# A graph layer on one core: adds two tiles apart, more reordered chunks, and a planned order of x loads

**Profiler page.** How to read it: one execution, slowest core, us unless ns; L and a number is a source line. 1 busy time by engine, 2 the same in 40 slices (tenths; PEclk the granted TensorE clock), 3 DMA queues, 4 the chain that set the end, 5 groups by cost and what they waited for, 6 DMA issues and landing times.

```text
span 891.5 us, 17119 instructions
## 1 busy us (share of the span) xinstructions
PE 727.1 (82%) x5202; PEld 632.5 (71%) x5202; DVE 630.0 (71%) x2032; ACT 528.4 (59%) x988; POOL 601.6 (67%) x450
## 2 busy tenths in 40 slices
PE   1474999999999999999998297739875799789885
PEld 1133877888787777778777296739775699789885
DVE  8995778778787787877666085418564488769875
ACT  2443466656666665665654185518564488679874
POOL 7777777777776778888768877777724454545540
PEclk9998899999999999999999698869898799989998
DMA  6898999998337765555784799999999999999998
GB/s 167 280 356 293 394 409 372 363 355 333 95 54 166 149 124 67 82 71 77 168 228 67 201 333 360 357 347 331 359 348 382 364 410 418 418 417 419 420 420 332
DMA packets 105754, 251.95 MB, mean 283 GB/s; under 512 B 22314, under 2 KB 52121, under 8 KB 99438
## 3 DMA queue, kind: packets, MB, share of 16 engines
q1 hardware_dynamic: 71214, 225.74, 67.0%
q0 software_dynamic: 34496, 25.72, 18.5%
HBM read 133.53 MB, written 117.87 MB: 282 GB/s over the span
## 4 chain that ended last, share of the span: by engine, by line
PE 38%; DMA 25%; ACT 12%; POOL 9%; issue 6%; DVE 6%; SPq 3%; ACTq 1%; DVEq 0%; POOLq 0%
PE bank L715 14%; DMA agg<-rows_io,agg_idx 10%; DMA edge_sb<-agg 9%; POOL agg L550 9%; PE bank L752 5%; PE bank L856 5%; DMA rows_io<-in_x_dram 4%; ACT work_sb L625 4%; PE bank L764 4%; DVE rows_io L1145 3%; ACT work_sb L599 3%; PE bank L702 3%; PE ps_mask L715 2%; ACT work_sb L603 2%; PE bank L708 2%
## 5 line engine op out<-in xcount | busy, mean ns | idle before, releaser
L550 POOL DMA_INDIRECT agg<-rows_io,agg_idx x196 | 304.6, 1554 | 87.7 <-issue 48.3
L1218 DVE SCALAR_TENSOR_TENSOR act<-act,bank 128x512 f32<-128x512 f32 x196 | 134.8, 688 | 139.3 <-ACT act L678 136.0
L536 POOL DMA_INDIRECT rows_io<-in_x_dram,dst_idx x196 | 190.4, 972 | 61.3 <-issue 59.4
L673 ACT ACTIVATE act<-bank,ln 128x512 f32<-128x512 f32 x196 | 134.8, 688 | 134.8 <-PE bank L856 132.3
L856 PE MATMUL bank<-ident,edge_sb 128*128 128x128 f32 x784 | 125.7, 286 | 84.0 <-DMA edge_sb<-agg 84.0
L715 PE MATMUL bank<-wo,act 128*128 128x128 f32 x1176 | 161.9, 283 | 0.2 <-DVE act L1218 0.2
L715 PEld LDWEIGHTS bank<-wo,act 128*128 128x128 f32 x1176 | 156.8, 200 | 4.4 <-issue 0.4
L856 PEld LDWEIGHTS bank<-ident,edge_sb 128*128 128x128 f32 x784 | 96.7, 148 | 88.6 <-DMA edge_sb<-agg 66.4
L678 ACT ACTIVATE act<-act,half 128x512 f32<-128x512 f32 x196 | 139.5, 712 | 0.0
L561 POOL TENSOR_TENSOR rows_io<-rows_io,bo_rows 128x1024 f32<-128x1024 f32 x29 | 68.6, 2370 | 97.4 <-DMA rows_io<-in_x_dram 97.3
L741 PE MATMUL bank<-work_sb 128*128 128x512 f32 (+3 forms) x392 | 115.7, 438 | 0.4 <-DVE work_sb L1046 0.4
(11 more groups left out here) (164 smaller groups left out, 1170.5 us busy)
## 6 DMA issues: line engine op xcount, KB each, us to landing
agg<-clear_sb SPq DMA_DIRECT2D x49, 1024.0 KB
edge_sb<-agg SPq DMA_DIRECT2D x98, 512.0 KB, 14.6
rows_io<-in_x_dram SPq DMA_DIRECT2D x62, 512.0 KB, 11.2
out_dram<-rows_io SPq DMA_DIRECT2D x62, 512.0 KB, 13.5
edge_sb<-src_padded SPq DMA_DIRECT2D x49, 256.0 KB, 4.3
clear_sb<-in_x_dram SPq DMA_DIRECT2D x21, 512.0 KB, 13.3
out_dram<-clear_sb SPq DMA_DIRECT2D x21, 512.0 KB, 12.2
work_sb<-in_x_dram SPq DMA_DIRECT2D x12, 512.0 KB, 9.4
```

Of the source, the lines that this page charges most:

```text
L536: gp.indirect_dma_start(rows_io[:, t * D : (t + 1) * D], None, x[:, :], bass.IndirectOffsetOnAxis(dst_idx[:, t : t + 1], 0)).then_inc(gath ...
L550: gp.indirect_dma_start(agg[:, :], bass.IndirectOffsetOnAxis(agg_idx[:, t : t + 1], 0), rows_io[:, t * D : (t + 1) * D], None, compute_op= ...
L673: act.activation(act2[u % RING][:, :], ps_z2[u % RING][:, :], ACT.Exp, bias=ln2[:, :]).then_inc(exp2, 1)
L1218: dve.scalar_tensor_tensor(act2[k][:, :], act2[k][:, :], LOG_CAP, ps_z2[k][:, :], ALU.min, ALU.max).then_inc(act2_sb, 1)
```

**Timings so far.**

| | us |
|---|---|
| median of three runs | 890.29 (889.71 to 891.0) |
| profiled execution, its own time | 893.28 |
| profiled execution, span | 891.5 |
| TensorE busy | 727.1 (82%) |
| VectorE busy | 630.0 (71%) |
| GpSimd busy | 601.6 (67%) |
| ScalarE busy | 528.4 (59%) |

**Task.**

```python
h = relu(layernorm(x))                                   # 100000 x 128
W = ssp(edge_attr @ W_f1 + b_f1) @ W_f2 + b_f2           # 25000 x 128, ssp(t) = softplus(t) - log 2
msg = (h @ W_in2f)[dst] * W * edge_weight[:, None]
agg = segment_sum(msg, src, num_segments=100000)
out = x + ssp(agg @ W_o1 + b_o1) @ W_o2 + b_o2
```

**Change tried.** Seven things differ. Adds of chunks 0 to 27 wait for the add two tiles back (`DISTANCE` 3 to 2), so for these chunks one product with a matching mask hands rows on to the next chunk in place of three, and one broadcast of the last rows in place of two. 28 chunks are reordered instead of 24 (`NATURAL` 25 to 21), so the cuts come after 28, 35 and 42 chunks. The scratch of the preparation begins two chunks earlier and has three place tiles instead of four. Six more clears of `agg` are issued ahead of the loop. `plan_x` computes at build time which buffer each block of x goes to and beside which block its load is issued, with five blocks in the work area issued ahead at the end of the edge stage and one more pair; the loads are spread evenly from block 14 to block 84. It takes the place of `refills`, `fill_next` and the rule `m % XSLOTS`.

```diff
-CLEARS_FIRST = 18
+CLEARS_FIRST = 24
-NATURAL = 25
-DISTANCE = 3
+NATURAL = 21
+DISTANCE = 2
 FAR_FROM = 4 * GROUP
-SCRATCH = 21
-PLACES = 4
+SCRATCH = 19
+PLACES = 3
-X_MORE = XEARLY + XWORK
 X_FROM = 28
 XFIRST = 14
-LATE = BLOCKS - XSLOTS
-X_AHEAD = 2
+X_AHEAD = 1
+X_LAST = 84
...
+def plan_x():
+    slot_of, pair, spent = list(range(XEARLY + XFIRST)), XFIRST, 0
+    slot_of += [XEARLY + XROWS + k for k in range(XWORK)]
+    ahead = [(XEARLY + XFIRST + k, None, None) for k in range(XWORK)]
+    beside = []
+    while pair < XFIRST + X_AHEAD:
+        ahead.append((len(slot_of), pair, None))
+        slot_of.append(XEARLY + pair)
+        pair += 1
+    for m in range(BLOCKS):
+        if m <= EAGER:
+            goal, base = BLOCKS, len(slot_of)
+        else:
+            goal = min(BLOCKS, base + -(-(m - EAGER) * (BLOCKS - base) // (X_LAST - EAGER)))
+        now = []
+        while len(slot_of) < goal:
+            block = len(slot_of)
+            if pair < XROWS and m >= PAIR_BLOCKS * (pair - CUT_CHUNKS[0] // 2):
+                now.append((block, pair, None))
+                slot_of.append(XEARLY + pair)
+                pair += 1
+            elif spent <= m - 3:
+                now.append((block, None, spent))
+                slot_of.append(slot_of[spent])
+                spent += 1
+            else:
+                break
+        base = len(slot_of) if m <= EAGER else base
+        beside.append(now)
+    assert len(slot_of) == BLOCKS
+    return slot_of, ahead, beside
...
-        x_sb = x_early + x_rows[0:XFIRST] + x_work + x_rows[XFIRST:]
+        x_tiles = x_early + x_rows + x_work
+        x_slot, x_ahead, x_beside = plan_x()
+        x_sb = [x_tiles[k] for k in x_slot]
...
-            def load_x_over_rows(m, pair):
-                sp.wait_ge(sum_ps, 2 * pair + 3)
-                for j in range(TPC):
-                    sp.wait_ge(scattered[j], 16 * (2 * pair + 2))
-                load_x(m, m)
+            def load_x_after(m, pair, spent):
+                if pair is not None:
+                    sp.wait_ge(sum_ps, 2 * pair + 3)
+                    for j in range(TPC):
+                        sp.wait_ge(scattered[j], 16 * (2 * pair + 2))
+                if spent is not None:
+                    sp.wait_ge(stored[spent % FLIGHTS], 16 * (spent // FLIGHTS + 1))
+                load_x(m)
...
-            for _ in range(X_AHEAD):
-                fill_next()
+            for load in x_ahead:
+                load_x_after(*load)
...
-            def refills(m):
-                eager = max(0, min(m, EAGER) - 3)
-                return min(LATE, eager + max(0, m - EAGER) * (LATE - EAGER + 3) // (XSLOTS + LATE - EAGER - 14))
...
-                            while waiting:
-                                fill_next()
                             sp.wait_ge(agg_done, 1)
...
-                refill(min(refills(m), waiting[0] + FLIGHTS - XSLOTS) if waiting else refills(m))
-                if waiting and m >= PAIR_BLOCKS * (waiting[0] - X_MORE - CUT_CHUNKS[0] // 2):
-                    fill_next()
+                for load in x_beside[m]:
+                    load_x_after(*load)
```

More of the change, by code:

```diff
@@ L408, in _, with load_x @@
                     clear(zb)
-            def load_x(m, k):
+            def load_x(m):
                 if m >= FLIGHTS:
                     sp.wait_ge(x_in[m % FLIGHTS], 16 * (m // FLIGHTS))
-                sp.dma_start(x_sb[k], block_rows(x, m)).then_inc(x_in[m % FLIGHTS], 16)
+                sp.dma_start(x_sb[m], block_rows(x, m)).then_inc(x_in[m % FLIGHTS], 16)
             sp.wait_ge(s_moved, 16)
@@ L419, in _ @@
                 if X_FROM <= n < X_FROM + XEARLY:
-                    load_x(n - X_FROM, n - X_FROM)
+                    load_x(n - X_FROM)
                 if n > NATURAL:
@@ L426, in load_agg @@
                 sp.dma_start(agg_in_sb[k], block_rows(agg, m)).then_inc(agg_in[k], 16)
-            def load_x_over_rows(m, pair):
-                sp.wait_ge(sum_ps, 2 * pair + 3)
-                for j in range(TPC):
-                    sp.wait_ge(scattered[j], 16 * (2 * pair + 2))
-                load_x(m, m)
+            def load_x_after(m, pair, spent):
[6 more added lines that the diff above has]
+                load_x(m)
             for m in range(XEARLY, XEARLY + XFIRST):
-                load_x_over_rows(m, m - XEARLY)
+                load_x_after(m, m - XEARLY, None)
             sp.wait_ge(fT_sb, CHUNKS)
@@ L455, in store @@
                     sp.wait_ge(stored[m % FLIGHTS], 16 * (m // FLIGHTS))
-                sp.dma_start(block_rows(out, m)[new:P, :], x_sb[m % XSLOTS][new:P, :]).then_inc(stored[m % FLIGHTS], 16)
-            def refills(m):
-                eager = max(0, min(m, EAGER) - 3)
-                return min(LATE, eager + max(0, m - EAGER) * (LATE - EAGER + 3) // (XSLOTS + LATE - EAGER - 14))
[L462 to L469, removed]
+                sp.dma_start(block_rows(out, m)[new:P, :], x_sb[m][new:P, :]).then_inc(stored[m % FLIGHTS], 16)
+            sent, asked = 0, ASLOTS
             def low_final(k):
@@ L500, in _ @@
                     sent += 1
-                refill(min(refills(m), waiting[0] + FLIGHTS - XSLOTS) if waiting else refills(m))
-                if waiting and m >= PAIR_BLOCKS * (waiting[0] - X_MORE - CUT_CHUNKS[0] // 2):
-                    fill_next()
-            assert late == LATE
+                for load in x_beside[m]:
+                    load_x_after(*load)
             for m in range(sent, BLOCKS):
@@ L559, in _ @@
                 gp.wait_ge(x_in[m % FLIGHTS], 16 * (m // FLIGHTS + 1))
-                rows = x_sb[m % XSLOTS].rearrange("p (r d) -> p r d", d=D)
+                rows = x_sb[m].rearrange("p (r d) -> p r d", d=D)
                 gp.tensor_tensor(rows, rows, bo2_rows[:, :].rearrange("p (a d) -> p a d", a=1).to_broadcast([P, RPP, D]), ALU.add).then_inc(biased, 1)
@@ L1226, in add_rows @@
                 dve.wait_ge(o_ps, b + 1)
-                rows = x_sb[m % XSLOTS][:, k * CHUNK : (k + 1) * CHUNK]
+                rows = x_sb[m][:, k * CHUNK : (k + 1) * CHUNK]
                 dve.tensor_tensor(rows, ps_o[b % RING][:, :], rows, ALU.add).then_inc(added, 1)
```

**Outcome.** Slower: a run takes 3.9% more time than it did.

The changed kernel takes 925.44 us (median of four runs, 924.49 to 926.43) against 890.64 us for the kernel before in the same comparison: 1.0388 times as long, 95% interval 1.0365 to 1.0411. It is slower by 35 us.

A forecast was written before the change was run, and what follows sets the result against it. The prediction took adds to delay the first agg loads to near 525 us, with transfers bounding the output stage from there. It summed 890 + 14 (later start) + 4 (contended adds) - 12 (evener x loads) = 896 us, range 874 to 912.

The forecast's parts named there:

- The adds fall behind by 45 us: GpSimd add chain, two in flight: 1.3 us lost in each of 13 quiet chunks (17), 1 us for half of 56 others (28).
- The products that TensorE saves do not set the end: Edge stage on TensorE: dropped products save 18 us, four more chunks' placing costs 6; the output start waits for adds instead.
- The forecast end of the edge products, 478 us: Edge stage on TensorE: the edge products, done near 489 before, should end near 478.
- The output stage starts at 525 us: SyncE's first agg loads: expected near 525, 22 us later, with the adds losing 45 us.
- the credit: Start of the output stage: needing 28 chunks of adds lets it start 22 us earlier if the adds kept pace.
- A later start costs two thirds of its delay: Transfer-bound output stage: 7 MB slip behind the new start, 2 MB of x come earlier; 5 MB are 14 us more.
- the evener plan of x loads gives back 12 us: Loads of x: spreading them more evenly gives back about 12 us.
- the 4 us that the forecast put on twelve more adds: Adds beside the output stage: twelve more under contention cost about 4 us.
- The rival that was named: Late adds share one burst and lose only 20 us; output starts near 500, for 879 us; no separate chance given.

**Why the prediction was wrong.**

The prediction was 896 us with a range of 874 to 912; the kernel takes 925.4, outside it, although the direction that was held likelier came true.

The main cause of the slowdown is that each add of chunks 0 to 27 waits for the one two tiles back in place of three. Set back to three tiles in the changed kernel, with all else kept, the time is 886.9 us, so this one part costs 38.5 us, more than the whole loss; put alone into the kernel before, it costs 41.6 us (932.05). GpSimd issues an add in 1.55 us with a gap of 0.3, so with two in flight an add is late once it takes more than about 3.4 us to land, and beside other transfers it does: over the first 114 adds the waits on landings were 66.3 us with two back and 19.7 with three.

Step by step:

- **The adds fall behind by 45 us: right in sum, by luck in part.** The add of the first tile of chunk 28 started at 479.1 us before and at 525.05 in the changed kernel, which is 46 us, one of them because the adds begin at 256.9 instead of 255.8. The loads of x behind chunk 27 moved from 481.0 to 526.9. But the forecast put 17 us on the 13 chunks that it took for quiet and 28 on the rest. In the kernel before, chunks 8 to 20 lie between the early loads of x and the loads over rows. Up to the first add of chunk 8 the chain lost 20.0 us (345.06 against 323.93, with 1.1 us of later begin taken off), from there to the first add of chunk 21 another 22.4 (465.32 against 421.77), and in the last seven chunks 2.4. So the parts were 22.4 and 22.4, and the two errors cancelled. The Trainium skill, in "DMA: Bandwidth & Descriptors", section "Anatomy of one DMA — SWDGE (gpsimd) path", has a cost of about 2 us for a transfer that does not shrink with its size and is mostly the receipt from the target memory. The adds here took longer than that: one of 64 KB landed after 3.2 us at the least. No run here varies the size of an add.
- **The products that TensorE saves do not set the end: right.** With two back alone in the kernel before, the edge products (the last products that hand rows on to the next chunk) ended 15 us earlier and the kernel ended 41.6 us later. The forecast end of the edge products, 478 us, was too early: the last one started at 484.6. The longer preparation moved the second chunk's products by 9 us (109.2 in place of 100.0), not 6; and two back saved 13 us (484.6 against 497.7 with three back in the changed kernel), not 18. The forecast took 275 ns, the mean duration of one of these matmuls, as the price of a product. A product is two such matmuls, and they overlap: a chunk's six took 0.67 us on the chain that ended last, and the two that are left 0.22.
- **The output stage starts at 525 us: wrong, it was 544.1.** This is the step that failed. The forecast credited the change with 22 us, because the first blocks of `agg` need 28 chunks of adds instead of 31. It overlooked that SyncE works in program order, and that the new plan puts one load of x over the rows of chunks 28 and 29 ahead of the loads of `agg`. So the start needed 30 chunks after all, and SyncE stood 12.9 us for them. With that load taken out of the way the first loads of `agg` went out at 526.1 (4.5 of the 18 us because the adds of chunk 27 had landed earlier in that execution), and the kernel took 918.15 us. With three back, where the adds kept pace, the credit did not appear either: the first loads of `agg` went out at 503.1, no earlier than before, because the edge products, with all their hand-on products again, then ended near 498 and the same load went out at 501.3.
- **A later start costs two thirds of its delay, and the evener plan of x loads gives back 12 us: wrong in size.** The forecast had 371 us from the first loads of `agg` to the end (896 - 525). It was 381 in the changed kernel (925.4 - 544.1) and 388 before (890.6 - 502.9). With two back alone in the kernel before, the start moved by 39.2 us and the end by 41.6: a late start is lost whole, and not for two thirds. The rest of the change, its longer preparation included, is worth 3.5 us with three back (886.9 against 890.4) and 6.6 with two (925.4 against 932.1), not 12; what the plan of x loads is worth alone was not measured, nor were the 4 us that the forecast put on twelve more adds beside the output stage.

Of the 29 us between forecast and result, 19 are the start that was put too early and 10 the stage that was put too short. The rival that was named, late adds that share one burst and lose only 20 us, did not come about: they lost 45. The other explanation, that the longer preparation, the reordering and the plan of x loads cost the time, is refuted by the 886.9 us with three back. When that one load of x was taken out from ahead of the loads of `agg`, only 7.3 us came back: the first loads of `agg` went out 18.0 us earlier, but TensorE's first product on them came only 12.7 us earlier. In that run the five loads of x issued from 522.5 on, with a median of 8.6 us to landing, were still on the way at 526.1. Whether they alone took the difference, and where the rest went by the end, stays open.

**What to carry to other kernels.**

Where transfers that must not overlap too closely run in a chain, the number in flight times the issue interval has to exceed the time to landing beside the other traffic, not in a quiet stretch: here two intervals of 1.86 us exposed 66 us of waits over 114 adds, whose landings took 4.3 us in the median and up to 6.9, and three exposed 20. Before paying for fewer products with a tighter order of such a chain, find out which of the two sets the next stage; here TensorE had 13 us of slack and the adds had none. And when the point from which a stage's loads may go is moved earlier, read the issuing engine's program order up to those loads: here one load with a later condition ahead of them held them for 12.9 us.

**What the runs showed of the hardware.**

The time that an add takes to land depends on what else is on the way: in the kernel before 3.3 us in the median of a stretch with only the two loads of each chunk, and up to 4.7; 5.4 in the median and up to 7.0 beside loads of 512 KB; 7.1 to 7.2 in the median and up to 9.7 from 480 us to the last add. Over the first 114 adds of the changed kernel two in flight left 66 us of waits; with three in flight, all else kept, 20 us were left.

The late start also cost TensorE its clock: from 490 to 530 us it had no matmul and the granted clock was 0.50, the lower of its two levels (1.2 GHz), and in the next 40 us it was 0.72. The kernel before, whose output stage began 41 us earlier, had 0.79 and 0.90 in these two stretches.

```profile
490.00:530.00 40.00, 0.00 (x0) 0.00 (x0) 0.00 (x0) 0.00 (x0) 29.57 (x20) 0.50 0.48 71
```

The Trainium skill, in "TensorE: Matmul & The Clock Gate", section "What's actually happening", calls the lower level the state of an idle engine that activity releases; the trace agrees. No run here separates what this adds to the time; TensorE was waiting for loads of `agg` in this stretch.
